# Feed-forward of a quantised transformer block: the rounding's factor made on GpSimd, the rounding placed behind the product of gate and up

### Which function is being tuned?

```python
# attention block: x = x + cross_attention(layernorm(x), ctx), 16 heads of 128
def activation_quant(x):                      # 8 bits, per row
    s = 127 / clip(max(abs(x), axis=-1), 1e-5, None)
    return clip(round(x * s), -128, 127) / s
def weight_quant(w):                          # ternary, per matrix
    s = 1.0 / clip(mean(abs(w)), 1e-5, None)
    return clip(round(w * s), -1, 1) / s
def bit_linear(x, w):
    return einsum('bsh,oh->bso', activation_quant(x), weight_quant(w))
def rms_norm(x, weight):
    return weight * x * rsqrt(mean(x * x, axis=-1) + 1e-6)
def ffn(x):
    h = silu(bit_linear(x, w_gate)) * bit_linear(x, w_up)     # 256 -> 1024
    return bit_linear(rms_norm(h, ln_weight), w_down)         # 1024 -> 256
x = x + ffn(layernorm(x))                     # x: 16 x 128 x 256
```

### What was edited?

The factor `hfa` = 127 * `hrr` / `hcl` was one VectorE instruction with two multiplications. Now POOL makes `hr7` = 127 * `hrr` right behind the root, and `hfa` = `hin` * `hr7` as the last instruction of its step. On VectorE the reciprocal `hin` moves in front of the clamp of x's scale, and the rounding `hr` moves from ahead of the product of gate and up to behind it. A constant column of 127 is set at the start. The waits that guard the reuse of `hva`, `hrr`, `hr7` and `hfa` change with it.

```diff
--- before.py
+++ after.py
@@ -259,6 +259,8 @@
         winv = sb("winv", [P, F_CHUNKS])
         wm127 = sb("wm127", [P, 3])
         rmse = sb("rmse", [P, 1])
+        c127 = sb("c127", [P, 1])
+        hr7 = sb("hr7", [P, SLOTS, 1])
         tern = raw[:, 0:3072].bitcast(F16)
         wgq = tern[:, 0:2048].rearrange("p (k n) -> p k n", k=KT)
         wuq = tern[:, 2048:4096].rearrange("p (k n) -> p k n", k=KT)
@@ -315,6 +317,7 @@
         f_va2 = sem("f_va2")
         f_hw = sem("f_hw")
         f_rr = sem("f_rr")
+        f_r7 = sem("f_r7")
         f_hm = sem("f_hm")
         f_hc = sem("f_hc")
         f_hi = sem("f_hi")
@@ -491,11 +494,12 @@
             pool.memset(ones_f[:, :], 1.0).then_inc(consts, 1)
             pool.memset(kqe[:, :, :], 1.0).then_inc(consts, 1)
             pool.memset(rmse[:, :], RMS_EPS).then_inc(consts, 1)
+            pool.memset(c127[:, :], 127.0).then_inc(consts, 1)
             pool.wait_ge(pchain, 2)
             for eye in (ident, ident_f):
                 pool.affine_select(out=eye[:, :], in_=eye[:, :], compare_op=ALU.not_equal, fill=1.0,
                                    base=0, pattern=[[-1, P]], channel_multiplier=1).then_inc(consts, 1)
-            pool.wait_ge(consts, 7)
+            pool.wait_ge(consts, 8)
 
             def roots(lo, hi):
 
@@ -609,12 +613,14 @@
                     need(pool, f_hr, b, g, 3, 2)
                     pool.tensor_tensor(hw[:, s, :], hh[:, s, :], lnr, ALU.mult).then_inc(f_hw, 1)
                     need(pool, f_sq, b, g, 3)
-                    need(pool, f_rr, b, g, 3, 4)
+                    need(pool, f_r7, b, g, 3, 4)
                     pool.tensor_tensor(hva[:, r, :], hss[:, r, :], rmse[:, :], ALU.add).then_inc(f_va2, 1)
                     need(pool, f_va2, b, g, 3)
-                    need(pool, f_s2, b, g, 3, 4)
+                    need(pool, f_hc, b, g, 3, 4)
                     pool.tensor_tensor(hrr[:, r, :], hva[:, r, :], negh[:, 0:1],
                                        ALU.pow).then_inc(f_rr, 1)
+                    need(pool, f_rr, b, g, 3)
+                    pool.tensor_tensor(hr7[:, r, :], hrr[:, r, :], c127[:, :], ALU.mult).then_inc(f_r7, 1)
                 if live(b, g, 0, B):
                     r = g % SLOTS
                     need(pool, f_xc, b, g, 0)
@@ -626,6 +632,12 @@
                     need(pool, f_hc, b, g, 4)
                     need(pool, f_out, b, g, 4, 4)
                     pool.tensor_tensor(hcd[:, r, :], hcl[:, r, :], wm127[:, 2:3], ALU.mult).then_inc(f_cd, 1)
+                if live(b, g, 4, B):
+                    r = (g - 4) % SLOTS
+                    need(pool, f_hi, b, g, 4)
+                    need(pool, f_r7, b, g, 4)
+                    need(pool, f_hr, b, g, 4, 4)
+                    pool.tensor_tensor(hfa[:, r, :], hin[:, r, :], hr7[:, r, :], ALU.mult).then_inc(f_s2, 1)
                 if now(b, g) == G + 2:
                     ffn_roots(1)
 
@@ -1262,31 +1274,20 @@
                                       apply_absolute_value=True).then_inc(f_xm, 1)
                 if now(b, g) == G + 2:
                     variances(ln_parts[1])
+                if live(b, g, 4, B):
+                    r = (g - 4) % SLOTS
+                    need(dve, f_hc, b, g, 4)
+                    dve.reciprocal(hin[:, r, :], hcl[:, r, :]).then_inc(f_hi, 1)
                 if live(b, g, 0, B):
                     r = g % SLOTS
                     need(dve, f_xm, b, g, 0)
                     need(dve, f_cg, b, g, 0, 4)
                     dve.tensor_scalar(xcl[:, r, :], xam[:, r, :], 1e-5, 1.0 / 127, ALU.max, ALU.mult).then_inc(f_xc, 1)
-                if live(b, g, 4, B):
-                    r = (g - 4) % SLOTS
-                    need(dve, f_hc, b, g, 4)
-                    dve.reciprocal(hin[:, r, :], hcl[:, r, :]).then_inc(f_hi, 1)
-                if live(b, g, 4, B):
-                    r = (g - 4) % SLOTS
-                    need(dve, f_hi, b, g, 4)
-                    dve.tensor_scalar(hfa[:, r, :], hin[:, r, :], hrr[:, r, :], 127.0,
-                                      ALU.mult, ALU.mult).then_inc(f_s2, 1)
                 if live(b, g, 0, B):
                     r = g % SLOTS
                     need(dve, f_xc, b, g, 0)
                     need(dve, f_xr, b, g, 0, 4)
                     dve.reciprocal(xsc[:, r, :], xcl[:, r, :]).then_inc(f_sx, 1)
-                if live(b, g, 4, B):
-                    s, r = (g - 4) % 2, (g - 4) % SLOTS
-                    need(dve, f_s2, b, g, 4)
-                    need(dve, f_hT_ps, b, g, 4, 2)
-                    dve.tensor_scalar(hr[:, s, :], hw[:, s, :], hfa[:, r, :], ROUND, ALU.mult,
-                                      ALU.add).then_inc(f_hr, 1)
                 if now(b, g) == 2 * G - 1:
                     center(1)
                 if live(b, g, AT_GU, B):
@@ -1297,6 +1298,12 @@
                     need(dve, f_hw, b, g, AT_GU, 2)
                     dve.scalar_tensor_tensor(out=hh[:, s, :], in0=TM[:, :], scalar=xcg[:, r, 1:2], in1=sil[s],
                                              op0=ALU.mult, op1=ALU.mult).then_inc(f_hh, 1)
+                if live(b, g, 4, B):
+                    s, r = (g - 4) % 2, (g - 4) % SLOTS
+                    need(dve, f_s2, b, g, 4)
+                    need(dve, f_hT_ps, b, g, 4, 2)
+                    dve.tensor_scalar(hr[:, s, :], hw[:, s, :], hfa[:, r, :], ROUND, ALU.mult,
+                                      ALU.add).then_inc(f_hr, 1)
 
             steps(dve, fill, early, step, drain, ffn)
 
@@ -1310,7 +1317,7 @@
                                     rhs=wo_f[:, 2 * i + j, :], start=True, stop=True)
                 ins.then_inc(A_ps, 1)
 
-            te.wait_ge(consts, 7)
+            te.wait_ge(consts, 8)
             def ln_transposes(at):
 
                 for i in range(*LN_AT.get(at, (0, 0))):
```

### Where does the old version spend its time?

The page is one execution under the profiler, slowest core; times in us unless marked ns, Lnnn a source line. Parts: engine busy times, 40 slices in busy tenths (PEclk is TensorE's granted clock), DMA queues, the critical chain, the costliest instruction groups (busy, mean ns, idle before and its releaser), DMA issues.

```text
span 467.2 us, 14674 instructions
## 1 busy us (share of the span) xinstructions
PE 406.7 (87%) x4462; PEld 314.6 (67%) x4462; DVE 424.5 (91%) x1245; ACT 423.0 (91%) x1460; POOL 386.6 (83%) x360
## 2 busy tenths in 40 slices
PE   0269868989999999999999999999989679788886
PEld 0247656758778777778778787787778455556555
DVE  3899998879999999999999999999989868999995
ACT  3599999969999999999999999999989579899972
POOL 2037676879999999999999999999989966888882
PEclk9976998989999999999999999999999999999998
DMA  8941933336535435445444344454454531000011
GB/s 292 430 177 25 303 73 78 68 71 156 113 90 119 107 90 125 99 106 118 90 112 112 90 113 112 92 118 105 100 129 92 114 69 24 11 25 34 22 36 57
DMA packets 140238, 50.18 MB, mean 107 GB/s; under 512 B 135856, under 2 KB 137904, under 8 KB 139312
## 3 DMA queue, kind: packets, MB, share of 16 engines
q1 hardware_dynamic: 139920, 48.78, 41.0%
q10 hardware_dynamic: 288, 1.05, 0.6%
HBM read 14.16 MB, written 2.10 MB: 35 GB/s over the span
## 4 chain that ended last, share of the span: by engine, by line
POOL 33%; issue 24%; DVE 20%; ACT 11%; PE 7%; DMA 3%; POOLq 1%; DVEq 1%; SPq 0%; ACTq 0%
POOL rkq L556 13%; POOL phl L568 7%; POOL work L546 6%; ACT work L724 5%; POOL qshl L533 4%; DVE ham L1241 3%; ACT work L748 2%; DMA stage<-in_wqP 2%; DVE work L1298 1%; DVE TM L1057 1%; POOL stage L610 1%; ACT qshl L746 1%; PE KQ L386 1%; POOL hrr L616 1%; DVE qhl L1075 1%
## 5 line engine op out<-in xcount | busy, mean ns | idle before, releaser
L724 ACT ACTIVATE work<-SO,nbias,rkq 128x128 f32<-128x128 f32 x256 | 110.5, 508 | 2.2 <-DVE kqe L1084 0.8
L556 POOL TENSOR_TENSOR rkq<-kqe,negh 128x8 f32<-128x8 f32 x65 | 106.7, 1641 | 6.0 <-DVE kqe L1084 5.9
L386 PE MATMUL KQ<-hT,wqs 128*128 (+1 forms) x1536 | 102.8, 225 | 2.0 <-DVE qhl L1075 2.0
L386 PEld LDWEIGHTS KQ<-hT,wqs 128*128 128x128 f16 x1536 | 95.2, 101 | 7.0 <-DVE qhl L1075 2.3
L533 POOL TENSOR_TENSOR qshl<-work,qshl 128x512 f16<-128x512 f32 x64 | 74.0, 1156 | 29.6 <-ACT work L748 29.6
L386 PE MATMUL EB<-As,ohl 128*128 128x256 f16 x768 | 95.0, 274 | 0.1
L386 PEld LDWEIGHTS EB<-As,ohl 128*128 128x128 f16 x768 | 75.4, 98 | 22.8 <-issue 0.6
L568 POOL TENSOR_TENSOR phl<-work,phl 128x512 f16<-128x512 f32 x64 | 74.1, 1158 | 8.4 <-DVE phl L1154 8.0
L546 POOL TENSOR_TENSOR work<-work,rinv 128x512 f32<-128x512 f32 x64 | 66.6, 1040 | 7.2 <-DVE rinv L1041 7.2
L386 PEld LDWEIGHTS SO<-kT,qhl 128*128 128x128 f16 x768 | 45.4, 99 | 27.9 <-DMA kT<-khl 17.9
L386 PE MATMUL SO<-kT,qhl 128*128 128x128 f16 x768 | 54.4, 221 | 9.9 <-DMA kT<-khl 5.8
(11 more groups left out here) (158 smaller groups left out, 913.6 us busy)
## 6 DMA issues: line engine op xcount, KB each, us to landing
xs<-in_xP SPq DMA_DIRECT2D x4, 512.0 KB, 21.1
stage<-in_wqP SPq DMA_DIRECT2D x4, 512.0 KB, 10.6
wvo<-in_woP SPq DMA_DIRECT2D x1, 2048.0 KB, 18.0
out<-wqs SPq DMA_DIRECT2D x16, 128.0 KB, 1.7
raw<-in_ctxT ACTq DMA_DIRECT2D x1, 1024.0 KB, 6.5
wvo<-in_wvP SPq DMA_DIRECT2D x1, 1024.0 KB, 13.7
raw<-in_ctxP SPq DMA_DIRECT2D x1, 1024.0 KB, 20.0
kT<-khl SPq DMA_TRANSPOSE x64, 2.8
```

The costliest lines, as they stand in the source:

```text
L386: last = matmul(out, lhsT=left(i), rhs=right(j), start=start and n == 0, stop=stop and n == 2)
L556: pool.tensor_tensor(rkq[:, g % 4, :], kqe[:, g % 2, :], negh[:, 0:2 * HG], ALU.pow).then_inc(root_ok, 1)
L724: ins = act.activation(pe[:, s, c], SB[:, c], ACT.Exp, scale=rkq[:, (g - AT_X + 1) % 4, HG + h:HG + h + 1], bias=nbias[:, s, h:h + 1], acc ...
```

### What were the times without the change?

| what | value |
|---|---|
| median of 3 runs | 469.65 us (466.9 to 472.0) |
| the profiled execution's own time | 468.96 us |
| its span | 467.2 us |
| VectorE (DVE) busy | 424.5 us, 91% |
| ScalarE (ACT) busy | 423.0 us, 91% |
| TensorE (PE) busy | 406.7 us, 87% |
| POOL busy | 386.6 us, 83% |

### Faster or slower?

Change in run time: +1.1%.

The changed kernel takes 473.54 us (median of 4 runs, 472.9 to 473.75) against 468.86 us for the kernel before (4 runs, 466.9 to 472.0): a ratio of 1.0113, 95% interval 1.0067 to 1.0158. The changed kernel is slower by about 1%, where no change was forecast, and the time lies outside the forecast range.

What follows compares the result with a forecast made beforehand. VectorE paced the stage before; after, a loop of VectorE and POOL was to take 4.44 us a step against 4.46. Some 14 steps give -0.3 us, the end about +0.3; forecast 469.4 us, range 466.6 to 472.4.

Steps and rivals of the forecast that it cites:

- What bounds the stage before: In the steady feed-forward stage VectorE sets the pace, its instructions without a gap, at 4.46 us a step.
- What VectorE saves: Taking the factor hfa off VectorE saves 0.13 us a step, so its own lap falls to about 4.33 us.
- What POOL's lap becomes: Two more one-column products at about 0.19 us each raise POOL's lap from 3.88 to about 4.3 us, using nearly all slack.
- The loop of the two engines: hh, POOL lap (4.3), rounding, VectorE lap (4.33) and 0.25 us handovers: 8.9 us for two steps, 4.44 us a step.
- The end: At the end of the feed-forward the last tile pays one handover to POOL and back, about +0.3 us.
- The forecast's strongest way to a slower kernel: New POOL products and handovers cost more: lap 4.65 us, 0.2 us lost per step, about 472.5 us; slower by over 1%: 0.08.

### Why was the prediction wrong?

The forecast was 469.4 us, as good as no change.

**The main cause.** The changed kernel is 1.1% slower (473.54 against 468.86 us, ratio 1.0113) because POOL's factor for the rounding is the last instruction of POOL's step, while the first instruction of POOL's next step waits for that same rounding: it writes the two-slot buffer that the rounding reads. POOL's way from that first instruction to the factor (3.83 us), the rounding (0.75 us) and two handovers thus stand one behind the other in every step, 4.7 to 4.9 us, where VectorE alone set 4.50 us before. With the factor made directly behind POOL's first product, and nothing else altered, the changed kernel took 466.52 us, 0.9989 of the kernel before (0.9949 to 1.0028), and its steady steps 4.33 us.

**What bounds the stage before: right.** VectorE's instructions stood without a gap and set the step of about 4.5 us.

**What VectorE saves: right.** Its lap, one step of its own instructions, was to fall from 4.46 to 4.33 us. After, a step of 4.77 us has 0.37 us of idle time, and the instruction behind an idle time starts without the overlap of about 0.08 us that a running sequence has: 4.77 - 0.37 - 0.08 = 4.32 us. The kernel with the factor made early runs at that pace, 4.33 us.

**What POOL's lap becomes: too long.** The lap, from the start of POOL's first product to the end of its last instruction in a step, was put at 4.3 us, from 3.88 us before plus two small products. It measures 3.83 us. The power on POOL took 0.98 us before, because VectorE's rounding ran at the same time, and takes 0.54 us now that the rounding is elsewhere (with only the rounding moved, and no product added, it takes 0.54 us too); the two products at 0.19 us each cost no more than that gives back.

**The loop of the two engines: the step that failed.** The forecast saw that VectorE's product of gate and up releases POOL, and that POOL's factor releases the rounding, and added this up to 8.9 us for two steps, 4.44 us a step. With POOL's lap at its real 3.83 us that loop comes to 4.2 us a step and doesn't bind at all. The forecast left out the third tie, the wait of POOL's first product for the rounding of the tile two back. It stands in the code around the change, but in the trace of before it never showed: the rounding came ahead of the product of gate and up there, so the wait for that product always ended later. The move of the rounding made the hidden wait the last one, and with the factor at the end of POOL's step it closes the loop in a single step, at 4.7 to 4.9 us: over all 16 tiles POOL's first product waits 12.4 us for the rounding, and the rounding 7.3 us for POOL's factor.

**The end: mis-sized.** One handover, +0.3 us, was put down for the last tile (and not added: 469.65 - 0.3 + 0.3 us is 469.65 us, and the forecast says 469.4 us). The last three steps lost 2.47 of the 5.26 us by which the 16 tiles' maxima spread: VectorE has no new tile there, and before the three steps took 11.38 us; the loop gets shorter only by one small product of POOL, and they take 13.85 us.

**The forecast's strongest way to a slower kernel** was 472.5 us by a POOL lap of 4.65 us. The size of the loss was near by luck, the reason was not the one given: POOL's lap became shorter, not longer.

**The two halves of the change by themselves.** The later rounding alone, with its factor still made on VectorE, left the time where it was (467.24 us, ratio 1.0012, 0.9979 to 1.0046), though POOL's first product waits for the rounding there too, 14.3 us over all tiles. The factor on POOL alone, with the rounding in its old place, took 490.36 us in its one run, at 5.95 us a step, since the product of gate and up then lies on the loop too: 23 us more than the kernel before (467.32 us beside it). The moved rounding is what brings that down to 1%; made early on POOL, the factor costs nothing that the runs show. Whether the version with the early factor is faster than the kernel before, by the 0.1 to 0.2 us a step that its trace shows, stays open: the interval holds 1.

### What carries over to other kernels?

When work moves to an engine with slack, count where in that engine's step the result appears, not only how much the step grows: here a product of 0.19 us, with the rounding moved behind the product of gate and up, went with a loss of 1% at the end of POOL's step and with none as the second instruction of it. List the waits for free buffers beside the waits for data around a moved instruction, those too that never show in the trace of before, since moving the reader of a buffer can make its reuse the last wait. A loop over two engines costs the sum of what lies on it in every step, and where the pipeline drains it doesn't shorten by work that falls away outside of it.

### What did the hardware show that was not expected?

A rounding on VectorE (128x1024 f32, from SBUF to SBUF) and an instruction of POOL hold each other up when they run together. With four slots for the buffer between them, the rounding lasted 2.89 us instead of 0.75 behind a product of POOL that had begun 0.01 us earlier; POOL's product of that size lasted 2.8 to 2.9 us instead of 2.36 behind a rounding; in the kernel before, POOL's power on one column 0.98 instead of 0.54 us; and, with the factor made early, a POOL product on two columns 0.65 to 0.72 instead of 0.19 us. Not every pair does this: the product of gate and up, which reads one operand from PSUM and one from SBUF, ran beside the power and left it at 0.54 us, and VectorE's maximum of h, over 1024 columns of SBUF, and POOL's large product ran side by side at their usual 1.21 and 2.37 us. So a third and a fourth slot for the buffer, which let the two instructions meet, gave a kernel slower than the one before (476.73 us, 1.0194 of it, 1.0099 to 1.0288), though its first five steps, in which the rounding kept its 0.75 us, averaged 4.48 us.
